# Value products of two blocks issued together, mask parts by chunk units, gate and blend at the chunk's end

**Trace summary.** One profiled execution on the slowest core, in us unless ns is written; L12 is line 12 of the kernel. 1 busy time (PEld: TensorE's weight loads), 2 busy tenths in 40 slices (PEclk: granted clock), 3 DMA queues, 4 the chain that ended last, 5 costly groups with the idle time before them and its releaser, 6 DMA issues.

```text
span 2851.9 us, 42511 instructions
## 1 busy us (share of the span) xinstructions
PE 2620.0 (92%) x15713; PEld 1323.4 (46%) x15713; DVE 1796.2 (63%) x4007; ACT 1119.3 (39%) x1708; POOL 1015.2 (36%) x1343
## 2 busy tenths in 40 slices
PE   4678888998599889999999999999999999999998
PEld 4455544333244435545454545455544444444444
DVE  7898835799545797696969696979414225521122
ACT  3344411575100446656565656565671001100000
POOL 3000000455577006667666766676770000000000
PEclk7789999999899889999999999999999999999999
DMA  9999993688899412111111111212107979899796
GB/s 341 363 403 355 364 402 117 278 351 318 332 404 404 169 56 89 71 60 71 60 71 60 71 63 69 85 46 93 60 5 312 387 305 382 322 360 388 299 407 283
DMA packets 76937, 647.27 MB, mean 227 GB/s; under 512 B 9777, under 2 KB 17969, under 8 KB 43361
## 3 DMA queue, kind: packets, MB, share of 16 engines
q1 hardware_dynamic: 54944, 559.96, 49.6%
q10 hardware_dynamic: 12992, 71.31, 6.6%
q0 software_dynamic: 8832, 13.81, 1.6%
HBM read 501.38 MB, written 143.65 MB: 226 GB/s over the span
## 4 chain that ended last, share of the span: by engine, by line
PE 67%; DVE 18%; DMA 6%; POOL 5%; issue 3%; ACT 2%; DVEq 0%; ACTq 0%; POOLq 0%; SPq 0%
PE PS L752 9%; PE PS L753 9%; PE PS L754 9%; PE PS L1077 8%; PE PS L984 8%; PE PS L1055 7%; PE PS L1059 6%; DVE work L1594 5%; PE PS L1091 4%; POOL adj_rows L706 3%; DMA adjT_tiles<-tiles 3%; PE PS L745 2%; DVE rs_part L1397 2%; DVE near L1694 2%; POOL maskb L724 1%
## 5 line engine op out<-in xcount | busy, mean ns | idle before, releaser
L1694 DVE CUSTOM_DVE_ANT_0 near<-PS,tiles 128x512 bf16<-128x512 f32 x683 | 454.4, 686 | 60.7 <-PE PS L984 59.5
L724 POOL TENSOR_TENSOR work<-work 128x256 f32<-128x256 f32 x512 | 374.3, 768 | 309.8 <-ACT work L1331 159.2
L724 POOL TENSOR_TENSOR maskb<-maskb 128x256 f32<-128x256 f32 x504 | 369.6, 771 | 162.5 <-PE PS L1077 145.4
L1331 ACT ACTIVATE maskb<-PS,zero 128x512 f32<-128x512 f32 x512 | 331.8, 688 | 197.5 <-PE PS L1059 195.4
L984 PE MATMUL PS<-R,qst 128*128 128x512 f16 x1024 | 387.2, 384 | 20.9 <-DVE rs_part L1694 10.6
L1331 ACT ACTIVATE work<-PS,zero 128x512 f32<-128x512 f32 x512 | 330.5, 688 | 192.9 <-PE PS L1059 192.7
L1055 PE MATMUL PS<-qst,R 128*128 128x256 f16 x2048 | 393.5, 274 | 4.1 <-ACT work L1331 2.8
L752 PE MATMUL PS<-tiles,XA 128*128 128x512 f16 x928 | 357.6, 385 | 41.3 <-DMA tiles<-adjT_tiles 33.0
L1059 PE MATMUL PS<-identb,tiles 128*128 128x256 bf16 x2048 | 391.9, 273 | 0.0
L753 PE MATMUL PS<-tiles,XA 128*128 128x512 f16 x928 | 357.3, 385 | 0.0
L754 PE MATMUL PS<-tiles,XA 128*128 128x512 f16 x928 | 356.0, 384 | 0.0
(11 more groups left out here) (263 smaller groups left out, 3667.7 us busy)
## 6 DMA issues: line engine op xcount, KB each, us to landing
tiles<-adjT_tiles SPq DMA_DIRECT2D x162, 2048.0 KB, 9.8
tiles<-in_adj_dram SPq DMA_DIRECT2D x34, 2048.0 KB, 10.6
key_segments<-tiles SPq DMA_DIRECT2D x32, 2048.0 KB, 6.6
adj_rows<-in_adj_dram SPq DMA_DIRECT2D x29, 2048.0 KB, 7.9
adjT_tiles<-tiles ACTq DMA_DIRECT2D x26, 2048.0 KB, 8.2
adjT_tiles<-R ACTq DMA_DIRECT2D x2, 2048.0 KB, 7.5
adjT_tiles<-adj_rows ACTq DMA_DIRECT2D x2, 2048.0 KB, 7.8
adjT_tiles<-work ACTq DMA_DIRECT2D x2, 2048.0 KB, 7.7
```

What stands on the lines that cost most here:

```text
L724: pool.tensor_tensor(even[:, pr, part], even[:, pr, part], odd[:, pr, part], ALU.add).then_inc(paired, 1)
L1331: act.activation(expo[g % 4][:, pr, half * CH:(half + 1) * CH], main_bank(n), ACT.Exp, bias=zero1[:, :], scale=ATT_SCALE / SPLIT ** 2).the ...
L1694: dve.tensor_tensor_reduce(out=junk[n % FIRST_RING], in0=first_bank(n), in1=mask_of(b)[:, t * CH:(t + 1) * CH], scale=1.0, scalar=-3.0e38, ...
```

**Old kernel.**

- time, median of 3 runs: 2855.12 us (2853.28 to 2855.49)
- the profiled execution's own time: 2853.73 us
- its span in the profile: 2851.9 us
- TensorE busy (PE): 2620.0 us (92%)
- VectorE busy (DVE): 1796.2 us (63%)
- ScalarE busy (ACT): 1119.3 us (39%)
- GpSimd busy (POOL): 1015.2 us (36%)
- the chain that ended last: PE 67%, DVE 18%, DMA 6%, POOL 5%, issue 3%, ACT 2%

**Computes.**

```python
q = (x @ Wq + bq).reshape(n, H, C)      # n = 4096, H = 4, C = 32
k = (x @ Wk + bk).reshape(n, H, C)
v = (x @ Wv + bv).reshape(n, H, C)
attn = jnp.einsum('nhc,mhc->hnm', q, k) / np.float32(np.sqrt(C))
mask = adj == 0.0
neg = jnp.where(mask[None], -jnp.inf, attn)
m = jnp.max(neg, axis=-1, keepdims=True)
...
e = jnp.where(mask[None], 0.0, jnp.exp(neg - jnp.where(all_inf, 0.0, m)))
denom = jnp.sum(e, axis=-1, keepdims=True)
alpha = e / jnp.where(denom == 0.0, 1.0, denom)
out = jnp.einsum('hnm,mhc->hnc', alpha, v)
out = jnp.transpose(out, (1, 2, 0)).reshape(n, C * H)
x_r = x @ Ws + bs
beta = jax.nn.sigmoid(jnp.concatenate([out, x_r, out - x_r], axis=-1) @ Wb)
return beta * x_r + (1.0 - beta) * out
```

**Patch.** The value products move from one per key block to two at each odd key block, except at the first two key blocks of a chunk. The mask parts of blocks 1 to 3 are placed by the chunk's unit (score) number, five units apart. Gate and blend of the last chunk's output, which were spread over the units in twelve parts, now stand together after the chunk's last score, around the last shift copy, and ScalarE's exponential of the gate moves from `kb` 9 to `kb` 30 in all chunks but the last.

```diff
-GATE_UNITS = {1 + 4 * part: part for part in range(BPC + 1)}
-BLEND_UNITS = {34 + 8 * part: part for part in range(BLEND_PARTS)}
-MASK_UNITS = {7 + 6 * part: part for part in range(PARTS)}
+MASK_UNITS = {first + PACE * part: (qb, part)
+              for qb, first in ((1, 9), (2, 39), (3, 69)) for part in range(PARTS)}
...
                     g = c * NB + kb
-                    if g >= 1:
+                    if kb == 0 and c >= 1:
+                        weigh_values(g - 1)
+                    elif kb == 1:
+                        weigh_values(g - 1)
+                    elif kb % 2 == 1:
+                        weigh_values(g - 2)
                         weigh_values(g - 1)
                     if g >= 3 and g % 2 == 1:
                         sum_weights(g - 3)
...
-                    if c >= 1 and kb == LEAD + 6:
+                    if c >= 1 and kb == (LEAD + 6 if c == NCH - 1 else NB - 2):
                         gate(c - 1)
...
                         take_score(c, qb, i // KT, i % KT)
-                        if i in MASK_UNITS and qb + 1 < BPC:
-                            make_mask_part((c + 1) * BPC + qb + 1, MASK_UNITS[i])
                         if shift_behind(c, qb, i) is not None:
                             place_shift(c, shift_behind(c, qb, i))
                         u = qb * PER_BLOCK + i
-                        if c >= 1 and u in GATE_UNITS:
-                            gate_part(c - 1, GATE_UNITS[u])
-                        if c >= 1 and u in BLEND_UNITS:
-                            blend_part(c - 1, BLEND_UNITS[u])
+                        if u in MASK_UNITS:
+                            b, part = MASK_UNITS[u]
+                            make_mask_part((c + 1) * BPC + b, part)
                     find_shift(c, qb)
+                if c >= 1:
+                    gate_sums(c - 1)
                 place_shift(c, BPC - 1)
+                if c >= 1:
+                    blend(c - 1)
```

**Outcome.** Run time went up by 0.56%.

The kernel after the change takes 2871.88 us (median of four runs, 2866.84 to 2873.01), the one before beside it 2854.2 us (2852.33 to 2855.49). The ratio is 1.0056 with a 95% interval from 1.0044 to 1.0068: slower by 17.7 us. The profiled execution took 2870.83 us, its span is 2869.0 us.

The account below looks back on a forecast made before the run. TensorE was taken to set the end in the attention stage. Tile switches saved -25 us, ScalarE's pacing took back +12 and VectorE's stalls +14: +1 us, so 2856 us, with a range of 2842 to 2871 us.

Parts of the forecast that it names:

- The saving of the switches: Attention stage, TensorE: each excursion to 32-column tiles that falls away saves 0.21 us; 120 of them save 25 us.
- VectorE's ten scores in a row: With next-chunk scores between, mask parts mid-burst lose about 0.5 us each on VectorE: 14 us over seven chunks.
- the forecast's slack of 0.35: Slack assumed for VectorE at a mask part in the middle of the ten-score burst: 0.35 us.
- the stalls before: Stalls in the kernel before, where next-chunk scores lie between: some 2 us a chunk.
- ScalarE paces the score parts where no scores of the next chunk lie between: Last chunk and each chunk's end: exponentials pace parts five to eight 0.60 us apart, taking back about 12 us.
- Gate and blend "stay off the path": At the chunk's end: gate, shift copy and blend fit into VectorE's idle time and stay off the path.

**Why the prediction missed the size of the loss.**

**Outcome.** Forecast were 2856 us, a change of about 1 us, with 2842 to 2871 us as the range; measured were 2871.88 us, 17.7 us slower and 0.9 us above that range. The main cause: with two value products issued together, ten score matmuls of the next chunk come through three banks with no value product between them, and mask parts on VectorE that stand among them stop TensorE. With only six mask parts a chunk moved, from behind the fifth of the ten scores to behind the eighth, the kernel took 2839.98 us, 31.9 us less, and TensorE's waits for VectorE's maxima fell from 22.7 to 1.3 us. Two thirds of that stall are not the mask part's work but GpSimd's: with GpSimd's adds cut to an eighth, mask parts at the same place took 0.69 us in place of 1.12, and a pair of key blocks lost 0.23 us in place of 0.65.

**The saving of the switches: right.** The forecast was 0.21 us for each excursion to 32-column tiles that falls away. A pair of key blocks with ten scores and no stall went from 8.71 us (3.92 and 4.79 between products) to 8.47, so 0.24. The forecast counted it for 15 excursions in each of eight chunks, 25 us; it shows in twelve pairs a chunk, in the seven chunks with scores of the next, 20 us. The Trainium skill, TensorEngine Tiling (Array Packing), Key Properties, says that a change of tiling mode drains TensorE; the trace of the kernel before agrees, with 0.09 us on the way in and 0.12 on the way out.

**VectorE's ten scores in a row: the right mechanism, mis-sized; this is the step that failed.** The forecast had 4 to 5 us of stalls per chunk against 2 before, 14 us over seven chunks. Adding up what each of the twelve pairs with ten scores takes beyond 8.47 us gives 7.1 us per chunk; before, beyond 8.71, it was 3.6, and 2.3 in the first chunk. That is about 25 us more over seven chunks. The term rested on the mean of a mask part, 0.92 us. That mean mixes two kinds, about 1.1 us beside GpSimd's adds and 0.69 beside none, and the parts in the middle of a burst are of the first kind, since the adds start right after the value products and last 6 us. With 1.12 us and the forecast's slack of 0.35, the stall would have come out at 0.77 in place of about 0.5 each; it was 0.65.

**Before was not free of it either.** With GpSimd's adds cut to an eighth the kernel before took 2838.5 us, 15.7 less; about 1.6 of that, in the two traces, is a stretch of the last chunk in which TensorE's granted clock stood at the lower level in the one (0.53 to 0.62) and not in the other. The forecast put the stalls before at 2 us a chunk, and beyond a pair's 8.71 us the trace has 3.6. With small adds in both kernels the change costs 7.6 us.

**ScalarE paces the score parts where no scores of the next chunk lie between: right, a little too large.** In the last chunk the parts came 0.58 us apart (forecast 0.60), a pair went from 6.72 to 6.96 us (forecast 7.06), and the chunk from 108.3 to 112.1, 3.8 us where the forecast lost 5. With single products in the last chunk alone it was 108.3 again, and the kernel took 2867.91 us.

**Gate and blend "stay off the path": wrong.** They fit into VectorE's idle time, as said, but the blend, with the mask parts behind it, runs beside GpSimd's adds at the chunk's end: these took 7.50 us in place of 6.53, and TensorE waited 1.0 us for them at each turn, 5.1 us over five turns. When only mask parts, gate and blend were moved, the adds took 7.85 to 7.94 us and TensorE waited 1.4 to 1.5; when only the products were merged, no such wait stood in the trace. Still, mask parts, gate and blend moved alone made the kernel 6.7 us faster (2847.37 us); the merged products alone made it 39.5 us slower (2893.62). The two do not simply add up: with the products merged, the moves are worth 21.7 us.

**The sum, mended** by what was measured: about -20 us for the switches (12 pairs a chunk at 0.24, seven chunks), +25 for VectorE's stalls, +4 for the last chunk, +3 for the merged pair without scores at each chunk's end (mostly from 6.72 to 7.14 us, 0.42 each), +4 for the pair at each turn, where TensorE waits for the adds (from 8.91 to 9.63 us and more): +16, against 17.7.

**What to carry to other kernels.**

Work that is merged on the engine that sets the end takes away gaps in which other engines caught up: count, for each ring, how many items now come in a row, and where the side work stands among them. Side work belongs behind the last items of such a row, where it falls into the next gap; here that alone was worth 32 us, and the kernel with merged products and mask parts so placed is 14 us faster than the one before (2839.98 against 2854.07). Price it by the instances at that place, not by its mean over the stage, when the mean mixes times beside a busy and an idle neighbour.

**What the runs showed of the hardware.**

A tensor_scalar on VectorE from float32 to bfloat16 within SBUF (128 x 1024) took 0.69 us while GpSimd was idle and mostly 1.0 to 1.2 beside GpSimd's adds (1.12 for one in the middle of a pair after the change); with the adds cut to an eighth all twelve of a chunk took 0.69, at most 0.74. GpSimd pays as well: eight adds took 5.53 us with no such work beside them, 5.97 with one mask part, 6.53 at a turn with three mask parts, 7.50 to 7.94 with four and blend as well. The score maxima, which read one operand from PSUM, kept their 0.69 us beside the adds. The Trainium skill, SBUF — State Buffer, Who interferes with whom, says that VectorE's two-port modes, which a tensor_scalar can enter, and its instructions with two SBUF inputs take a port pair that GpSimd shares, and that the other engine is then blocked; the trace agrees, by 0.43 us for a mask part, and by the 1.0 us that the adds grew at the turn.
